# Per-load semaphores, two load issuers and a new place for the constants in the start-up of a two-layer gated cross-attention kernel

## The diff under test

Every first load but the two gates' and the two biases' gets a semaphore of its own, and the products wait only for what they read. ScalarE issues the loads of `wkx`, `ident` and the gates, and SyncE the others, the context first. GpSimd's order is changed: the variance's deviation (`rs`) of the first element comes ahead of `pick`, the biases and `xb`, and the memsets of `k8` and `v8` stand directly ahead of its first `e` job; what writes into those tiles (`load_parts`, `v8`, `vv`) waits for `k_set`. PSUM is zeroed in two parts, and four products of zeros run on bank 0 once the first part is done. The scheduler's orders are otherwise the same.

```diff
-        first = [(ident[:], a["ident"]), (wkx[:], a["wkx"]), (wqx[:], a["wqx"]), ...]
-        W_FIRST, W_LOADS = 16 * len(first), 16 * len(loads)
-        MEMSETS, X_SETS = 8, 3
+        W_LOADS = 16 * len(loads)
+        X_SETS, K_SETS = 3, 5
...
         # sync
             def load_parts(s, b):
                 sp.wait_ge(*after(s, "sw", b))
+                sp.wait_ge(k_set, K_SETS)
...
+            load_ctx("X", 0)
             load_x(0)
-            load_ctx("X", 0)
-            for dst, src in first:
-                engine.dma_start(dst, src).then_inc(w_first, 16)
+            engine.dma_start(wqx[:], a["wqx"]).then_inc(loaded["wqx"], 16)
+            engine.dma_start(wvx[:], a["wvx"]).then_inc(loaded["wvx"], 16)
+            for dst, src in bias:
+                engine.dma_start(dst, src).then_inc(loaded["bo"], 16)
...
-            sp.wait_ge(c_set, MEMSETS)
...
         # tensor
-            pe.wait_ge(w_first, W_FIRST)
+            pe.wait_ge(c_set, X_SETS)
             pe.wait_ge(ps_set, 1)
+            for _ in range(EARLY_FILLERS):
+                early = mm(psum[:, 0, 0:SEQ], mxA[:, 0, :], mxA[:].rearrange("p t n -> p (t n)"), start=True, stop=True)
+            early.then_inc(warmed, 1)
+            pe.wait_ge(ps_set, 2)
...
+                    pe.wait_ge(loaded["wkx"], 16)      # kp; ident, wqx and wvx in the same way
...
         # scalar
-            act.wait_ge(w_first, W_FIRST)
+            engine.dma_start(wkx[:], a["wkx"]).then_inc(loaded["wkx"], 16)
+            engine.dma_start(ident[:], a["ident"]).then_inc(loaded["ident"], 16)
...
+            act.wait_ge(loaded["graw"], 32)
...
         # vector
-            nc.vector.memset(psum[:], 0.0).then_inc(ps_set, 1)
+            nc.vector.memset(psum[:, 0:1], 0.0).then_inc(ps_set, 1)
+            nc.vector.memset(psum[:, 1:BANKS], 0.0).then_inc(ps_set, 1)
...
                 elif name in ("v8", "vv"):
+                    dve.wait_ge(k_set, K_SETS)
...
         # gpsimd
-            for tile in (*k8["F"], *k8["B"], v8["F"], v8["B"]):
-                engine.memset(tile[:], 1.0).then_inc(c_set, 1)
-            pool.wait_ge(w_first, W_FIRST)
...
             for s, name, b, k in ORDER["POOL"]:
+                if (s, name, b, k) == ("X", "e", 0, 0):
+                    for tile in (*k8["F"], *k8["B"], v8["F"], v8["B"]):
+                        engine.memset(tile[:], 1.0).then_inc(k_set, 1)
...
                 elif name == "xb":
+                    if (s, b) == ("X", 0):
+                        first_constants()              # pick, then the two biases
```

More of the change, by code:

```diff
@@ L41 @@
         ("B", "mr"): 1.7, ("C", "out"): 1.5}
-START = 13.
+START = {"PE": 13., "DVE": 0., "ACT": 13., "POOL": 0., "SP": 0.}
+EARLY_FILLERS = 4
 MODE = {("X", "mx"): 1, ("X", "e"): 1, ("X", "out"): 1, ("F", "mx8"): 1, ("F", "e8"): 1, ("B", "mx8"): 1, ("B", "e8"): 1,
@@ L124, in plan_x @@
     plan_norm(p, "X", b, ("SP", "X", "xin", b, 0), [("PE", "X", "qp", b - 1, 0)])
-    p.job("POOL", "X", "xb", b, 0, .75, ("SP", "X", "xin", b, 0), ("POOL", "X", "xs", b - 1, 1))
+    p.job("POOL", "X", "xb", b, 0, .75, ("SP", "X", "xin", b, 0), ("POOL", "X", "xs", b - 1, 1),
+          ("POOL", "X", "rs", 0, 0))
     for k in range(2):
@@ L196, in plan_f @@
     plan_stack(p, "F", b, 3.9, 6, ("ACT", "F", "qk", b, 0), ("PE", "F", "e8", b - 1, NPAIR - 1))
-    p.fill("DVE", 0, "F", "v8", b, 0, .45, .33, [("ACT", "F", "ln", b, 0)], [("PE", "F", "pv8", b - 1, 3)])
+    p.fill("DVE", 0, "F", "v8", b, 0, .45, .33, [("ACT", "F", "ln", b, 0)],
+           [("PE", "F", "pv8", b - 1, 3)])
     plan_moe(p, "F", b, 2, ("DVE", "F", "oT", b - 1, 1))
@@ L268, in schedule @@
     at = dict.fromkeys(jobs, 0.)
-    free = {"PE": START, "DVE": 0., "ACT": START, "POOL": 0., "SP": 0.}
+    free = dict(START)
     could = {e: [key for key in jobs if key[0] == e and left[key] == 0] for e in free}
@@ L464, in build @@
         S = {s: {n: sem(n + s) for n in COUNTS[s]} for s in COUNTS}
-        w_first, w_loaded, c_set, tanh_done, bias_done = sem("w_first"), sem("w_loaded"), sem("c_set"), sem("tanh_done"), sem("bias_done")
-        ps_set, picked = sem("ps_set"), sem("picked")
+        w_loaded, c_set, k_set, tanh_done, bias_done = sem("w_loaded"), sem("c_set"), sem("k_set"), sem("tanh_done"), sem("bias_done")
+        ps_set, picked, warmed = sem("ps_set"), sem("picked"), sem("warmed")
+        loaded = {n: sem("ld_" + n) for n in ("ident", "wkx", "wqx", "wvx", "graw", "bo")}
         def bank(s, name, b, k):
@@ L498, in build @@
                       (we[s][:].rearrange("p (e n) -> p e n", e=NE), a["we" + s].rearrange("e k n -> k e n"))]
[L499 to L503, removed]
-        W_FIRST, W_LOADS = 16 * len(first), 16 * len(loads)
-        MEMSETS, X_SETS = 8, 3
+        bias = [(bo[n][:], a["bo" + n].rearrange("(o n) -> o n", o=1).broadcast_to([P, P])) for n in "XB"]
+        W_LOADS = 16 * len(loads)
+        X_SETS, K_SETS = 3, 5
         FIRST_STAGES = "X"
@@ L590, in _ @@
                     pe.wait_ge(w_loaded, W_LOADS)
-                    pe.wait_ge(c_set, MEMSETS)
                 for former in FORMER[s, name, b, k]:
@@ L595, in _ @@
                 for _ in range(WARMERS[s, name, b, k]):
+                    pe.wait_ge(loaded["ident"], 16)
+                    pe.wait_ge(loaded["wqx"], 16)
                     mm(ps[:, 0:SEQ], ident[:], wqx[:, 0:SEQ], start=True, stop=True)
@@ L610, in _ @@
                 elif name == "vp":
+                    pe.wait_ge(loaded["wvx"], 16)
                     pe.wait_ge(*after("X", "ctx", b))
@@ L755, in _ @@
             act = Waiter(engine)
-            act.wait_ge(w_first, W_FIRST)
+            engine.dma_start(wkx[:], a["wkx"]).then_inc(loaded["wkx"], 16)
+            engine.dma_start(ident[:], a["ident"]).then_inc(loaded["ident"], 16)
+            engine.dma_start(graw[:, 0:2], a["g_xattn"].rearrange("(o n) -> o n", o=1).broadcast_to([P, 2])).then_inc(loaded["graw"], 16)
+            engine.dma_start(graw[:, 2:4], a["g_ffn"].rearrange("(o n) -> o n", o=1).broadcast_to([P, 2])).then_inc(loaded["graw"], 16)
+            act.wait_ge(loaded["graw"], 32)
             nc.scalar.activation(gates[:], graw[:], ACT.Tanh).then_inc(tanh_done, 1)
@@ L879, in _ @@
                     dve.wait_ge(w_loaded, W_LOADS)
-                    dve.wait_ge(c_set, MEMSETS)
                 if name == "ls":
@@ L914, in _ @@
                     dve.wait_ge(*is_full("X", "mT", b - 1))
-                    dve.wait_ge(c_set, X_SETS)
+                    dve.wait_ge(warmed, 1)
                     h, t = divmod(k, QT)
@@ L1011, in _, with first_constants @@
             engine.memset(ones[:], 1.0).then_inc(c_set, 1)
-            for tile in (*k8["F"], *k8["B"], v8["F"], v8["B"]):
-                engine.memset(tile[:], 1.0).then_inc(c_set, 1)
-            pool.wait_ge(w_first, W_FIRST)
[L1015 to L1021, removed]
+            def first_constants():
+                pool.wait_ge(loaded["ident"], 16)
+                engine.tensor_tensor(pick[:], ident[:, 0:XH // 2].rearrange("p (h o) -> p h o", o=1).broadcast_to([P, XH // 2, P]),
+                                     ident[:, 64:64 + XH // 2].rearrange("p (h o) -> p h o", o=1).broadcast_to([P, XH // 2, P]),
+                                     ALU.add).then_inc(picked, 1)
+                pool.wait_ge(loaded["bo"], 32)
+                pool.wait_ge(tanh_done, 1)
+                for n, s in enumerate("XB"):
+                    engine.tensor_scalar(bo[s][:], bo[s][:], gates[:, n:n + 1], None, ALU.mult).then_inc(bias_done, 1)
             for s, name, b, k in ORDER["POOL"]:
+                if (s, name, b, k) == ("X", "e", 0, 0):
+                    for tile in (*k8["F"], *k8["B"], v8["F"], v8["B"]):
+                        engine.memset(tile[:], 1.0).then_inc(k_set, 1)
                 if name == "rs":
+                    pool.wait_ge(c_set, X_SETS)
                     pool.wait_ge(*after(s, "mv", b))
@@ L1029, in _ @@
                 elif name == "xb":
+                    if (s, b) == ("X", 0):
+                        first_constants()
+                    pool.wait_ge(bias_done, 2)
                     if s == "X":
```

## What the kernel has to compute

```python
x = x + jnp.tanh(g_xattn[0]) * _L0_xattn_ref(_layernorm(x), ctx_768, ...)   # 8 heads of 64
x = x + jnp.tanh(g_ffn[0])   * _L0_ffn_ref(_layernorm(x), ...)              # 16 heads of 8, plus 8 experts, top 2
x = x + jnp.tanh(g_xattn[1]) * _L1_xattn_ref(_layernorm(x), ctx_768, ...)   # 16 heads of 8 over the context
x = x + jnp.tanh(g_ffn[1])   * _L1_ffn_ref(_layernorm(x), ...)              # 8 experts, top 2

def _layernorm(x, axis=-1, eps=1e-05):
    m = jnp.mean(x, axis=axis, keepdims=True)
    v = jnp.var(x, axis=axis, keepdims=True)
    return (x - m) / jnp.sqrt(v + eps)
# each attention: softmax(q k^T * scale) v, then a projection (none in L0_ffn)
```

## Baseline

| | |
|---|---|
| median of 3 runs | 736.36 us (733.67 to 737.97) |
| profiled execution's own time | 737.18 us |
| its span | 735.3 us |
| PE (TensorE matmul) busy | 649.0 us, 88% |
| DVE (VectorE) busy | 520.3 us, 71% |
| ACT (ScalarE) busy | 401.1 us, 55% |
| POOL (GpSimd) busy | 401.2 us, 55% |
| the chain that ended last | PE 54%, DVE 21%, POOL 8%, ACT 8%, issue 5%, DMA 2% |
| `L609 PE MATMUL` (products of the first keys) | x64, mean 665 ns |
| `L596 PE MATMUL` at 31.50 us | filler products, 12 instructions, 2.86 us |

### Profiler output for the unedited kernel

How to read it: one execution, slowest core, us unless ns; L and a number is a source line. 1 busy time by engine, 2 the same in 40 slices (tenths; PEclk the granted TensorE clock), 3 DMA queues, 4 the chain that set the end, 5 groups by cost and what they waited for, 6 DMA issues and landing times.

```text
span 735.3 us, 14119 instructions
## 1 busy us (share of the span) xinstructions
PE 649.0 (88%) x5616; PEld 338.8 (46%) x5616; DVE 520.3 (71%) x993; ACT 401.1 (55%) x562; POOL 401.2 (55%) x551
## 2 busy tenths in 40 slices
PE   3998997899899999999999998999999897897882
PEld 1564453554345533554454544554364444343541
DVE  2607557698758787897869787897778658958513
ACT  2463547456845675458655784558543861573350
POOL 7275784771575567628565566636663685040234
PEclk9999999999999999999999999999999999999898
DMA  6130324410060045102350046104420434210000
GB/s 184 40 71 18 75 44 65 98 45 2 9 139 3 12 95 104 44 12 68 78 98 2 20 95 115 28 14 86 89 48 12 89 81 111 44 45 8 2 8 8
DMA packets 64369, 40.62 MB, mean 55 GB/s; under 512 B 5032, under 2 KB 62320, under 8 KB 64304
## 3 DMA queue, kind: packets, MB, share of 16 engines
q1 hardware_dynamic: 64304, 39.72, 25.2%
HBM read 22.80 MB, written 16.91 MB: 54 GB/s over the span
## 4 chain that ended last, share of the span: by engine, by line
PE 54%; DVE 21%; POOL 8%; ACT 8%; issue 5%; DMA 2%; SPq 1%; POOLq 0%; DVEq 0%
PE psum L737 9%; PE psum L649 8%; PE psum L636 7%; DVE mx8B L992 7%; DVE mxA L917 3%; ACT probB L825 3%; PE psum L706 3%; PE psum L609 3%; PE psum L725 3%; PE psum L693 3%; PE psum L614 2%; ACT probX L806 2%; PE psum L700 2%; PE psum L640 2%; PE psum L596 1%
## 5 line engine op out<-in xcount | busy, mean ns | idle before, releaser
L992 DVE TENSOR_REDUCE mx8B<-psum 128x2 f32<-128x1024 f32 x128 | 148.3, 1215 | 13.7 <-PE psum L706 13.2
L825 ACT ACTIVATE probB<-psum 128x1024 f32<-128x1024 f32 x128 | 125.7, 1026 | 18.1 <-PE psum L725 17.6
L917 DVE TENSOR_REDUCE mxA<-psum 128x2 f32<-128x1024 f32 x64 | 76.7, 1217 | 35.2 <-PE psum L620 35.0
L806 ACT ACTIVATE probX<-psum 128x1024 f32<-128x1024 f32 x64 | 65.4, 1026 | 49.0 <-PE psum L640 48.7
L987 DVE TENSOR_REDUCE mx8F<-psum 128x4 f32<-128x1024 f32 x64 | 75.8, 1219 | 11.0 <-PE psum L700 10.0
L636 PE MATMUL psum<-qA,kA 64*128 64x256 f32 x512 | 76.9, 393 | 0.6 <-ACT mrow L779 0.5
L825 ACT ACTIVATE probF<-psum 128x1024 f32<-128x1024 f32 x64 | 63.4, 1023 | 16.9 <-PE psum L725 16.0
L1048 POOL TENSOR_TENSOR sums<-sums,probX 128x512 f32<-128x512 f32 x32 | 40.6, 1270 | 56.8 <-ACT probX L806 55.5
L737 PE MATMUL psum<-probB,v8B 128*9 128x256 f32 x1024 | 64.1, 393 | 4.6 <-ACT probB L825 2.8
L649 PE MATMUL psum<-probX,vX 128*64 128x256 f32 x512 | 62.1, 385 | 2.4 <-ACT probX L806 2.4
L706 PE MATMUL psum<-k8B,q8B 48*128 48x512 bf16 x256 | 47.2, 388 | 12.0 <-DVE mx8B L992 6.9
(11 more groups left out here) (203 smaller groups left out, 1262.3 us busy)
## 6 DMA issues: line engine op xcount, KB each, us to landing
k8B<-k_dK SPq DMA_DIRECT2D x16, 384.0 KB, 6.0
k_dK<-partsK SPq DMA_DIRECT2D x8, 384.0 KB, 2.6
q8F<-q_dF SPq DMA_DIRECT2D x16, 192.0 KB, 4.5
k8F<-k_dF SPq DMA_DIRECT2D x16, 192.0 KB, 5.1
q8B<-q_dB SPq DMA_DIRECT2D x16, 192.0 KB, 3.8
k_dK<-partsK SPq DMA_DIRECT2D x8, 256.0 KB, 2.9
cTX<-in_ctxT SPq DMA_DIRECT2D x8, 192.0 KB, 2.7
cTK<-in_ctxT SPq DMA_DIRECT2D x8, 192.0 KB, 3.1
```

Of the source, the lines that this page charges most:

```text
L806: nc.scalar.activation(prob[s][k % SLOTS[s]][:], ps, ACT.Exp, scale=float(XD) ** -0.5).then_inc(done["ACT"], 1)
L825: nc.scalar.activation(prob[s][(units * b + k) % SLOTS[s]][:], ps, ACT.Exp, scale=float(D8) ** -0.5).then_inc(done["ACT"], 1)
L917: nc.vector.tensor_reduce(mxA[:, t, h:h + 65:64], ps.rearrange("p (i n) -> p i n", i=2), AX.X, ALU.max, negate=True).then_inc(drained, 1)
L992: nc.vector.tensor_reduce(mx8[s][:, t, 2 * p:2 * p + 2], ps.rearrange("p (i n) -> p i n", i=2), AX.X, ALU.max, negate=True).then_inc(drain ...
```

## Timing with the edit

Slower: a run takes 0.84% more time than it did.

| | before | after |
|---|---|---|
| median | 737.97 us (733.67 to 738.88, 5 runs) | 743.19 us (742.15 to 744.71, 5 runs) |
| ratio, 95% interval | | 1.0084 [1.0056, 1.0111] |
| span of the profiled execution | 735.3 us | 740.3 us |
| PE busy | 649.0 us | 654.3 us |
| mean granted TensorE clock over the span | 0.984 | 0.971 |

The changed kernel is slower by 0.84% by the ratio; the medians lie 5.2 us apart. The two profiles differ above all in the first 60 us.

A forecast was written before the change was run, and what follows sets the result against it. The first 16 us were taken as bound by loads, then GpSimd. First score products 7 to 9 us early, nearly all spent again on the moved 9.5 us memsets: 0 us gained, give or take 2; 735.3 us, range 730.8 to 739.0.

The forecast's parts named there:

- TensorE starts earlier, its first score products 7 to 9 us ahead: Kernel start: first keys at about 5.2 us, transposes at about 9.1, 6.9 us earlier; a faster clock up to 2 more.
- The lead carries through to the split, which would end at 25.5 to 27.5 us: GpSimd's splitting of stage K's first keys, which ended at 34.35 us before, would end at 25.5 to 27.5 us.
- The memsets last 9.5 us and hold up the v8 drain and the first `e` products: After GpSimd's split: memsets end at 35 to 37 us; first e products come at 35.4 to 37.5, against 35.52.
- 0 us gained, give or take 2, and 735.3 us for the case that the banks are first needed later: At the first e product nearly all the early start is spent; 735.3 us allows a little for banks needed later.
- The case of the later banks: If the PSUM banks held by the v8 drain are first needed some products later, 3.5 to 5.5 us stay.
- The clock rises early and gives up to 2 us more: TensorE at the start works without the 1.3 us gap, so its clock rises earlier, giving up to 2 us more.
- Slower, at about 739.5 us, as the strongest way to the other side: No early clock rise, memsets end at 37 or 39 us, e products 2 to 4 us later; slower by over 0.5%: 0.14.

## Looking back

### Why the prediction was wrong

**The main cause.** GpSimd's 9.5 us of memsets were moved to where everything waited for them: directly ahead of its first sums, behind its split of stage K's keys. VectorE's drain of the first v8 values waits for them, holds a PSUM bank meanwhile, and TensorE stood 7.05 us at the first `e` product. The changed kernel takes 743.19 us. With the same memsets put ahead of the split, behind VectorE's second `xh` (its normalised x), where TensorE does not wait for them, and nothing else changed, it took 735.02 us. The two were not run side by side; against the kernel before, each beside its own runs, the ratios are 1.0084 for the changed kernel and 0.999 for this one. This move alone, made in the kernel before, took 748.25 us against 735.53.

**TensorE starts earlier, its first score products 7 to 9 us ahead.** Right and slightly too small: 9.7 us (15.05 against 24.75 us). The way there was not the one that I added up. I had the transposes follow four keys of 3.78 us, at 9.1 us. The first keys took 1.98 us, behind the products of zeros, and the transposes came at 8.74 us because they waited 1.57 us for VectorE's `xh`.

**The lead carries through to the split, which would end at 25.5 to 27.5 us.** Wrong, and this is the first step that failed. It ended at 31.39 us, only 3.0 us earlier than before. I followed TensorE and GpSimd, not VectorE's list, in which the second element's statistics and `xh` stand ahead of the first reduction. Its x was issued behind all the bulk loads, at 13.84 us, and VectorE idled 9.67 us for it. In the kernel before, that wait (3.41 us) lay beside a TensorE that was late itself; once TensorE was early it became the limit. With this load issued 2.6 us earlier and nothing else changed, the split ended at 25.35 us, so the forecast 25.5 to 27.5 us was what the start could give without this wait. With the load issued 2 us earlier and the memsets clear, the kernel took 727.86 us instead of 735.02.

**The memsets last 9.5 us and hold up the v8 drain and the first `e` products.** Right in kind: 9.51 us (31.33 to 40.84), and the first `e` product is the first to wait. It came at 41.42 us, where I had 35.4 to 37.5. The 4 us over the upper end are the lead that had been lost upstream of the split.

**0 us gained, give or take 2, and 735.3 us for the case that the banks are first needed later.** The sum does not follow from its own terms. A first `e` product at 35.4 to 37.5 us, against 35.52, is a loss of up to 2 us and no gain. The case of the later banks, in which 3.5 to 5.5 us would stay, was not open: the kernel's own bank plan names the v8 product of stage K as the one whose drain the first `e` product waits for, in both kernels, and the 3.5 to 5.5 us were given without a working. The range ended at 739.0 us, below the 739.5 us of my own slower case.

**The clock rises early and gives up to 2 us more.** By the durations it did rise early (the first keys in 1.98 us). But it did not stay up, for the step left out what a wait would do to it. TensorE waits 4.42 us behind the second x, the granted clock from 25 to 30 us is 0.50, stage K's first keys take 2.07 us instead of 1.13, and 1.5 us of the lead go between the first reduction and the end of the split. The wait that I did predict does the same. TensorE idles from about 34.4 to 41.4 us, the granted clock from 40 to 45 us is 0.50 (1.2 GHz), and a group of four `e` products takes 1.06 us instead of 0.63. With the second x earlier and the memsets left in place, the first `e` product came when it did in the kernel before (35.37 against 35.52 us), and the first `pv` product still came 2.6 us later. So even a shift as I forecast it would not have come out at nothing. The Trainium skill, in "TensorE: Matmul & The Clock Gate", says that the array is gated to 1.2 GHz after idling (section "What's actually happening") and advises against idle gaps between bursts of products (section "Why this matters for your kernels"); the trace agrees, with a clock of 0.50 behind the gap of 7.05 us.

**Slower, at about 739.5 us, as the strongest way to the other side.** I named the right direction, for a wrong reason (the clock not rising early, or memsets stretched by the reductions; the two large ones took 6.96 us in both kernels, and also beside reductions, where they were put ahead of the split), and gave slower by over 0.5% a chance of only 0.14. The sum by the trace is +5.9 us at the first `e` product and +7.9 us at the reciprocal of the first sums; at the last store +5.0 us are left. What gave back 2.9 us in between was not tried. Nor is the whole 5.8 us of the run with only the second x earlier accounted for: the reciprocal of the first sums comes 2.6 us late (62.38 against 59.79 us), and where the rest is lost stays open.

### What to carry to other kernels

Work that is moved "off the start" lands somewhere: list who waits for it there, and what they hold in the meantime (here a PSUM bank, and through it TensorE), before counting the start as won. When an engine in a pipeline is made 9 us earlier, walk down the in-order list of each other engine for items of the next element that stand ahead of the needed one; their loads become the limit. Price a new idle gap of TensorE twice, once as the wait and once as the slow products behind it. Before a sum is given two cases (this bank or a later one), look into the bank plan, which decides between them.

### What the runs showed of the hardware

- **A GpSimd memset can stop a VectorE operation altogether.** The two fp32 `TENSOR_SCALAR` of 128x128 from SBUF to SBUF took 0.60 us alone. Beside a chain of memsets they took 8.76 and 9.56 us in two runs, and were let go when the large memsets were done. The longest single memset of the chain took 3.51 us, so they were kept out over several of them. Even beside the 1.04 us `pick` they took 1.31 us in the changed kernel. Reductions out of PSUM beside the same memsets were not touched (five in 5.74 us), nor was `BATCH_NORM_STATS2` beside them (0.42 us for two in the kernel before). The Trainium skill, in "SBUF — State Buffer", section "SBUF: two separate sides", says that VectorE and GpSimd share one port pair as an exclusive lock for a whole instruction, which a VectorE operation needs in a 2-port mode, or with two SBUF inputs against a GpSimd operation that reads SBUF. A memset reads nothing, so by that rule `xh` waits only if it runs in a 2-port mode, which no row shows; that the memset had the pair first and `xh` waited for it agrees with the traces, with 8.76 us against 0.60.
- **The first keys ran at full speed behind products of zeros.** Eight instructions of zeros (3.66 us) ran in the time in which PSUM was being zeroed, and the first keys behind them took 1.98 us, against 3.78 us as the first work of the kernel before. The windows give a granted clock of 1.00 for both starts, so here only the durations show it. No run left the zeros out with the rest unchanged, so that they are the cause is argued and not shown.
